# The index scores' relu stays in its PSUM banks, and VectorE accumulates from there

## What was changed

ScalarE's relu writes back into the banks it reads, the three SBUF buffers are gone, VectorE reads the banks, TensorE waits for the accumulation three tiles before in place of the relu, and ScalarE no longer waits for VectorE.

```diff
-        relu = place("relu", [P, 3, S])
...
-        relu_ok = ev("relu_ok", "act", 3)
+        relu_ok = ev("relu_ok", "act")
...
-                        r, ago = index_slot(u, i)
+                        r, _ = index_slot(u, i)
                         act.wait_ge(is_full.sem, is_full.at(n))
-                        act.wait_ge(acc_ok.sem, acc_ok.at(n, ago))
-                        act.activation(relu[:, r, 0:EXT[i]], scores_psum(r, EXT[i]), ACT.Relu).then_inc(relu_ok.sem, relu_ok.step)
+                        act.activation(scores_psum(r, EXT[i]), scores_psum(r, EXT[i]), ACT.Relu).then_inc(relu_ok.sem, relu_ok.step)
...
                         dve.wait_ge(relu_ok.sem, relu_ok.at(n))
-                        dve.scalar_tensor_tensor(a, relu[:, r, 0:EXT[i]], iw[:, i, bass.ds(h, 1)], a, ALU.mult, ALU.add).then_inc(acc_ok.sem, acc_ok.step)
+                        dve.scalar_tensor_tensor(a, scores_psum(r, EXT[i]), iw[:, i, bass.ds(h, 1)], a, ALU.mult, ALU.add).then_inc(acc_ok.sem, acc_ok.step)
...
                         r, ago = index_slot(u, i)
-                        pe.wait_ge(relu_ok.sem, relu_ok.at(n, ago))
+                        pe.wait_ge(acc_ok.sem, acc_ok.at(n, ago))
```

## The program it belongs to

```python
idx_scores = einsum('bqh,bhqk->bqk', iw, relu(einsum('bqhd,bkd->bhqk', iq, ik)))   # 16 heads of 128
idx_scores = where(causal, idx_scores, -inf)
_, top_idx = top_k(idx_scores, 128)
```

## Where the time went without the edit

| | |
|---|---|
| time, median of 3 runs | 3654.36 us (3653.21 to 3658.9) |
| span of the profiled execution | 3660.2 us |
| busy over the span: TensorE, VectorE, ScalarE, GpSimd | 88%, 63%, 47%, 39% |
| accumulation, line 1127 | 299.1 us in 224 calls, mean 1390 ns |
| one head in the first batch's index stage (line 1113's start at 228.10 us to its start at 241.78) | 13.7 us |
| one head in the second batch's (two heads, line 1113's starts at 658.13 and 696.12) | 19.0 us |

### Profiler output for the unedited kernel

One profiled execution on the slowest core, in us unless ns is written; L12 is line 12 of the kernel. 1 busy time (PEld: TensorE's weight loads), 2 busy tenths in 40 slices (PEclk: granted clock), 3 DMA queues, 4 the chain that ended last, 5 costly groups with the idle time before them and its releaser, 6 DMA issues.

```text
span 3660.2 us, 61004 instructions
## 1 busy us (share of the span) xinstructions
PE 3219.4 (88%) x19240; PEld 2849.1 (78%) x19240; DVE 2305.4 (63%) x4120; ACT 1712.8 (47%) x3254; POOL 1439.2 (39%) x1130
## 2 busy tenths in 40 slices
PE   5687357658999998999999898999999999999993
PEld 5566245547888886788888778999999999999993
DVE  4799989997888885355655524455554545454544
ACT  3343223334555554255555524555555555555552
POOL 3453223433344443234333323444444444444445
PEclk9898668879999999999999999999999999999997
DMA  6200020021111114300000155555555565655556
GB/s 218 88 13 29 27 81 11 11 77 42 46 50 44 50 44 161 126 28 30 21 32 25 40 194 200 194 204 196 205 192 203 192 206 194 208 192 203 192 201 221
DMA packets 122082, 429.23 MB, mean 117 GB/s; under 512 B 13088, under 2 KB 20256, under 8 KB 119840
## 3 DMA queue, kind: packets, MB, share of 16 engines
q1 hardware_dynamic: 102000, 374.43, 29.8%
q0 software_dynamic: 6848, 29.36, 2.1%
q10 hardware_dynamic: 13168, 24.65, 1.8%
HBM read 353.95 MB, written 74.45 MB: 117 GB/s over the span
## 4 chain that ended last, share of the span: by engine, by line
PE 65%; DVE 18%; issue 10%; ACT 2%; DMA 2%; POOL 1%; DVEq 1%; SPq 0%; POOLq 0%; ACTq 0%
PE banks L441 21%; PE banks L442 20%; PE banks L443 20%; DVE acc L1127 6%; DVE m L988 2%; PE banks L1672 2%; DVE acc L996 1%; DVE PT_lo L1226 1%; DVE turned L1115 1%; DVE probs L1209 1%; DVE scaled L1113 1%; PE banks L1740 1%; DVE turned L1114 1%; POOL ow_lo L1490 1%; DMA g_b<-ys_d,slots 0%
## 5 line engine op out<-in xcount | busy, mean ns | idle before, releaser
L1506 POOL TENSOR_TENSOR wdn_lo<-we,wdn_hi 128x512 fp32r<-128x512 f32 x322 | 571.8, 1776 | 837.4 <-ACT wdn_hi L860 837.4
L441 PE MATMUL banks<-xeT_hi,wgu_hi 128*128 (+1 forms) x2576 | 730.0, 283 | 1.5 <-DVE xeT_lo L1300 1.5
L443 PE MATMUL banks<-xeT_hi,wgu_lo 128*128 (+1 forms) x2576 | 729.6, 283 | 0.0
L442 PE MATMUL banks<-xeT_lo,wgu_hi 128*128 (+1 forms) x2576 | 729.5, 283 | 0.0
L1444 POOL TENSOR_SCALAR probs<-probs,rinv 128x128 f32<-128x128 f32 (+6 forms) x224 | 349.7, 1568 | 686.9 <-DVE rinv L1215 686.9
L1017 DVE TENSOR_TENSOR wgu_lo<-we,wgu_hi 128x1024 fp32r<-128x1024 f32 x324 | 397.1, 1226 | 175.8 <-ACT wgu_hi L850 167.8
L441 PEld LDWEIGHTS banks<-xeT_hi,wgu_hi 128*128 128x128 f32 x2576 | 494.0, 192 | 14.9 <-issue 1.9
L442 PEld LDWEIGHTS banks<-xeT_lo,wgu_hi 128*128 128x128 f32 x2576 | 494.0, 192 | 11.6
L443 PEld LDWEIGHTS banks<-xeT_hi,wgu_lo 128*128 128x128 f32 x2576 | 493.9, 192 | 0.0
L1308 DVE TENSOR_TENSOR hf<-banks,sg 128x256 f32<-128x256 f32 x322 | 136.8, 425 | 373.6 <-ACT sg L842 373.6
L850 ACT ACTIVATE wgu_hi<-we 128x1024 fp32r<-128x1024 f32 x322 | 335.5, 1042 | 0.0
(11 more groups left out here) (250 smaller groups left out, 7868.8 us busy)
## 6 DMA issues: line engine op xcount, KB each, us to landing
we<-in_we SPq DMA_DIRECT2D x324, 768.0 KB, 4.2
oT_d<-oT SPq DMA_DIRECT2D x64, 256.0 KB, 2.1
oT_raw<-oT_d SPq DMA_DIRECT2D x32, 512.0 KB, 3.5
xs_d<-zero SPq DMA_DIRECT2D x23, 512.0 KB, 5.4
xe<-xs_d SPq DMA_DIRECT2D x23, 512.0 KB, 5.6
ys_d<-ye ACTq DMA_DIRECT2D x23, 512.0 KB, 4.7
wh_raw<-in_wh SPq DMA_DIRECT2D x32, 320.0 KB, 2.9
ow_raw<-in_ow SPq DMA_DIRECT2D x32, 256.0 KB, 3.6
```

Of the source, the lines that this page charges most:

```text
L441: pe.matmul(out, left[0], right[0], start=start, stop=False, skip_group_check=True)
L442: pe.matmul(out, left[0], right[1], start=False, stop=False, skip_group_check=True)
L443: return pe.matmul(out, left[1], right[0], start=False, stop=stop, skip_group_check=True)
L1506: pool.tensor_tensor(wdn[1][:, 1 - q, :], we[:, (m + 1) % NWR, 2 * D:], plain(wdn[0][:, 1 - q, :]), ALU.subtract).then_inc(wdnlo_ok.sem, w ...
```

## On the chip

Run time went down by 1.8%.

The kernel after takes 3592.64 us (3590.4 to 3593.42, 4 runs) against 3656.63 us before (3653.21 to 3659.57, 4 runs): 64 us less, a ratio of 0.9819 with a 95% interval of 0.9805 to 0.9833 (estimated from the single runs; the two medians give 0.9825, inside it). The forecast was 3568 us, 3545 to 3600.

What follows compares the result with a forecast made beforehand. The prediction took VectorE to set the pace in the index stages, its accumulations held up by GpSimd. Savings of 40 us in the first batch and 46 in the second, 86 in all, gave 3568 us, range 3545 to 3600.

Steps and rivals of the forecast that it cites:

- VectorE sets the pace and saves about 3.3 us a head, all on the path: Index stages: accumulation costs 9.6 us a head, 6.3 us undisturbed; reading PSUM removes about 3.3 us of VectorE a head.
- A head of the first batch comes to 11.2 us: First batch's index stage: a head falls from 13.7 to 11.2 us, saving 2.5 us, 40 us over sixteen heads.
- VectorE's forecast need of 10.4 us: First batch's index stage: VectorE's work a head after the change, beside TensorE's 11.7 us with its stalls inside.
- A head of the second batch comes to 16.1 us, VectorE's need with 0.4 us of waiting for tiles: Second batch's index stage: 19.0 - 3.3 + 0.4 = 16.1 us a head, saving 2.9 us, 46 us over sixteen heads.
- TensorE three tiles ahead and no more: Index stages: a bank group comes free only after the accumulation, which limits how far TensorE can run ahead.
- The time ends above the old one if PSUM reads are as slow and the late release adds 0.6 us a head: Index stages: accumulations stay as long, late bank release adds 19 us over 32 heads, 3673 us; slower by over 0.2%: 0.06.
- The sum forecast: Both index stages: 40 us from the first batch and 46 from the second, 86 us saved.

## Review

### Why the prediction held in its mechanism and overrated the second batch

The main cause of the gain is that VectorE's accumulation no longer shares SBUF reads with GpSimd. Before, it had two SBUF operands and took 1390 ns a call; with one of them in PSUM it takes 881. With the operands left in SBUF and only GpSimd's additions and subtractions cut to a few columns, the kernel before fell from 3658.7 to 3558.2 us, and 512 columns took 744 ns against 742 from PSUM. With the same cut the changed kernel stayed at 3592.1 us and 880 ns. So the place of the operand matters here only through GpSimd. In the trace before, 31 of the 32 accumulations over 1024 columns had no GpSimd operation beside them and took 1273 ns, about what they take from PSUM (1284); 384 columns fell from 1514 to 608 ns, and GpSimd's own 512-column addition from 1703 to 1293 ns. The Trainium skill, page "SBUF — State Buffer", section "Who interferes with whom", states that a VectorE instruction with two SBUF inputs contends with a GpSimd instruction that reads SBUF, and that one with at most one SBUF input, outside the two-port modes, does not. The same page of the Trainium skill, section "Summary: rules for kernel authors", states that the second to issue blocks fully until the first finishes. This case's traces agree with both: a 640-column accumulation that began first took 0.88 us and the GpSimd addition beside it 1.90, and an 896-column one that began together with a GpSimd subtraction took 2.21 us, against 1.15 from PSUM, and the subtraction its usual 1.27.

Point by point:

- *VectorE sets the pace and saves about 3.3 us a head, all on the path.* The saving was right, a little low: the seven widths cost 9.7 us a head before and 6.2 after, about 3.5 less. That all of it is on the path was not right: a head became 2.8 us shorter in the first batch and 2.0 in the second.
- *A head of the first batch comes to 11.2 us.* It came to 10.87, and from 200 to 260 us TensorE is busy 59.73 us and VectorE 54.99, so the pace has passed to TensorE; the same matmuls took 10.45 us a head where GpSimd's work was cut and the SBUF copy kept, so some 0.4 us of the 10.87 is still the shallower queue. No row stood behind the 0.8 us between VectorE's forecast need of 10.4 us and 11.2. The first batch's stretch gained 40.5 us in the trace, where 40 had been forecast; that is in part luck, as each later head gained 0.3 us more than forecast and the first two together only 1.6 us (26.4 before, 24.7 after).
- *A head of the second batch comes to 16.1 us, VectorE's need with 0.4 us of waiting for tiles.* This is the step that failed. It came to 16.97 us, and the stretch gained 28.0 us instead of 46. Sixteen heads that are 0.87 us too long make 14 of these 18 us; the other 4 were not followed. From 560 to 680 us VectorE is idle 12.67 of 120 us, 1.8 us a head in place of 0.4. The limit was named (TensorE three tiles ahead and no more), but the 0.4 us had no row behind it and left TensorE's clock out. In fact TensorE stops for 3.3 us in one head of a pair and 5.5 in the other, while VectorE ends the search and turns the next head's queries; its granted clock falls to 0.50, the 1.2 GHz level, and the wide tiles behind (768 to 1024 columns) come out late. Two runs show the two parts of it. With GpSimd's work cut in the kernel before, where three tiles in SBUF stand behind the three in the banks, VectorE was nearly as fast and TensorE's clock 0.90 over those 120 us, yet VectorE was busy for 119.03 of them. With the changed kernel's TensorE kept at work through most of that wait, by products written again over themselves, it took up the next tile no earlier, but the clock stayed at 1.00, VectorE was idle 7.31 us, the head took 16.1 us and the kernel 3579.1 us, 13.6 less, even with the extra matmuls.
- *The time ends above the old one if PSUM reads are as slow and the late release adds 0.6 us a head.* The late release put alone into the kernel before cost 3 us in all, not 19: with accumulations of 1392 ns VectorE stays busy for 118.81 of 120 us. The release is dear behind a fast VectorE: with GpSimd's work cut in both, the kernel with the SBUF copy was 34 us faster than the one without.

The sum forecast was 86 us; 64 were measured by the medians, and 68.5 in the two index stages of the traces. The remaining 4.5 us lie within what single executions of one kernel differ by (3653.2 to 3662.5 us before).

### What to carry to other kernels

Where one VectorE operation's duration doesn't follow its width, look which engine is at work in the slow calls and in the quick ones: two SBUF operands beside a busy GpSimd can cost as much again (2158 ns against 1151 here), and moving one operand to PSUM, or GpSimd's work elsewhere, takes that away. Working in place in PSUM also takes a buffer out of the chain: count how many tiles the producer can be ahead afterwards, and price that at the speed the consumer will have, not the one it has now: the late release cost 3 us behind the slow VectorE, and doing without the copy 34 us behind the fast one. When a producer is TensorE and will wait some microseconds for its banks (3.3 to 5.5 us here), price the tiles behind the wait at the half clock too.

### What the runs showed of the hardware

- The hold-up stands inside the instruction's duration, not in idle time: 896 columns took 2158 ns before and 1151 ns after, while VectorE's idle time ahead of that form was 0.3 us over 32 calls. In the first batch of the kernel before VectorE showed 59.46 busy of 60 us, and about 3.5 of the 13.7 us of a head were hold-up.
- ScalarE's relu from PSUM costs about the same back into PSUM as into SBUF: 1008 ns for 1024 columns in both, 902 against 921 ns for 896, 368 against 381 ns for 256, by form over the first index stage.
- The granted clock fell in a wait or after it. In one head of the second batch after the change, TensorE stood still for 3.30 us ahead of 552.18 us with the clock at 1.00, took up its work, and ran at 0.50 from 554 to 556 us, in the middle of the wide tiles. In the next it stood still for 5.53 us ahead of 570.00 us; the clock was 0.80 over 566 to 568 us and 0.50 from 568 to 574 us, so the fall came in the wait.
